# Attention block and mixture of experts on one core: the opening, unit 0 and unit 1 in another order

**Profiler page.** How to read it: one execution, slowest core, us unless ns; L and a number is a source line. 1 busy time by engine, 2 the same in 40 slices (tenths; PEclk the granted TensorE clock), 3 DMA queues, 4 the chain that set the end, 5 groups by cost and what they waited for, 6 DMA issues and landing times.

```text
span 2274.0 us, 34385 instructions
## 1 busy us (share of the span) xinstructions
PE 2172.6 (96%) x12890; PEld 1194.3 (53%) x12890; DVE 1634.9 (72%) x2864; ACT 1042.0 (46%) x2051; POOL 362.8 (16%) x334
## 2 busy tenths in 40 slices
PE   4899999999996889999999999999999999999997
PEld 1345455555463455564646556465555646556463
DVE  6398898898785778758758775875876687587441
ACT  4256676575443254434615534362552535255150
POOL 1014334334232101000010110101011010100101
PEclk7999999999998999999999999999999999999999
DMA  7759999576663534533544453454445355343201
GB/s 239 221 160 240 234 257 204 140 194 135 145 191 79 153 116 125 147 79 94 143 115 100 128 146 76 113 143 95 121 107 140 84 116 145 88 116 94 42 6 24
DMA packets 353064, 300.99 MB, mean 132 GB/s; under 512 B 242459, under 2 KB 242459, under 8 KB 352384
## 3 DMA queue, kind: packets, MB, share of 16 engines
q1 hardware_dynamic: 331136, 256.63, 41.2%
q0 software_dynamic: 21760, 42.14, 9.9%
HBM read 163.84 MB, written 93.01 MB: 113 GB/s over the span
## 4 chain that ended last, share of the span: by engine, by line
PE 86%; DVE 5%; DMA 3%; issue 2%; SPq 2%; ACT 1%; POOL 0%; another core or an unknown queue 0%; DVEq 0%; POOLq 0%; ACTq 0%
PE bank L1964 34%; PE bank L1907 28%; PE bank L1819 20%; DMA reg_d<-in_w 2%; PE bank L1896 1%; PE bank L1774 1%; PE bank L1741 1%; PE bank L1785 1%; DMA reg_e<-reg_e 1%; SPq L484 1%; SPq L476 1%; DVE wm L1481 0%; PE bank L1734 0%; DMA reg_d<-in_wmod 0%; DVE reg_e L1522 0%
## 5 line engine op out<-in xcount | busy, mean ns | idle before, releaser
L1964 PE MATMUL bank<-reg_b,reg_c 128*128 128x512 f16 x3840 | 833.6, 379 | 18.2 <-DVE reg_e L1442 17.2
L1964 PEld LDWEIGHTS bank<-reg_b,reg_c 128*128 128x128 f16 x3840 | 375.8, 98 | 470.8 <-DVE reg_e L1442 18.6
L1819 PE MATMUL bank<-reg_c 128*128 128x512 f16 x2304 | 511.4, 381 | 11.5 <-DMA reg_c<-reg_a 11.5
L1907 PE MATMUL bank<-reg_e,reg_a 128*128 128x320 f16 x2880 | 450.2, 300 | 8.1 <-DVE reg_e L1513 4.5
L1819 PEld LDWEIGHTS bank<-reg_c 128*128 128x128 f16 x2304 | 223.7, 98 | 274.9 <-issue 20.1
L1907 PEld LDWEIGHTS bank<-reg_e,reg_a 128*128 128x128 f16 x2880 | 281.7, 98 | 122.8 <-DVE reg_e L1513 4.8
L731 POOL DMA_INDIRECT out_dram<-reg_e,midx x80 | 139.9, 1749 | 1044.1 <-DVE reg_e L1446 933.0
L940 ACT ACTIVATE reg_e<-bank,b1s 128x320 f32<-128x320 f32 x120 | 63.2, 527 | 410.0 <-PE bank L1907 410.0
L1907 PE MATMUL bank<-reg_e,reg_d 128*128 128x320 f16 x1440 | 234.7, 301 | 8.2 <-DVE reg_e L1536 8.2
L1442 DVE SCALAR_TENSOR_TENSOR reg_e<-bank,inv,reg_e 128x512 f32<-128x512 f32 x80 | 59.8, 748 | 241.8 <-PE bank L1964 241.8
L1907 PEld LDWEIGHTS bank<-reg_e,reg_d 128*128 128x128 f16 x1440 | 140.3, 98 | 68.0 <-DVE reg_e L1536 9.2
(11 more groups left out here) (227 smaller groups left out, 2600.3 us busy)
## 6 DMA issues: line engine op xcount, KB each, us to landing
reg_d<-in_w SPq DMA_DIRECT2D x232, 512.0 KB, 4.4
slot_rows<-zrow SPq DMA_DIRECT2D x32, 516.0 KB, 5.1
reg_b<-in_x SPq DMA_DIRECT2D x16, 1024.0 KB, 7.6
out_dram<-reg_b SPq DMA_DIRECT2D x16, 1024.0 KB, 7.3
reg_d<-in_w SPq DMA_DIRECT2D x8, 1024.0 KB, 8.8
slot_rows<-zrow SPq DMA_DIRECT2D x32, 129.0 KB, 5.0
reg_d<-in_wmod SPq DMA_DIRECT2D x4, 1024.0 KB, 14.4
reg_e<-mod_rows SPq DMA_DIRECT2D x7, 512.0 KB, 9.6
```

The source lines that it names most:

```text
L1819: ins = mm(dst[:, :], wqs[:, ws, kc, e0:e0 + P], xns[:, j % 2, xs, kc, :], start=kc == 0 and xs == 0 and ws == 0, stop=kc == KC - 1 and ws ...
L1907: ins = mm(dst[:, 0:CAP], w[ws][:, c, p * P:(p + 1) * P], xs_of[:, KC * xs + 2 * i + c, j * CAP:(j + 1) * CAP], start=first and c == 0 and ...
L1964: ins = mm(bank_y[i % 2][:, :], hid[:, hs, hc, t * P:(t + 1) * P], w2s[:, ws, hc, :], start=k == 0 and hs == 0 and ws == 0, stop=k == HC - ...
```

**Starting point.**

- median of 3 runs: 2270.05 us (2268.99 to 2272.29)
- profiled execution: 2275.81 us, span 2274.0 us
- mean granted clock of TensorE: 0.982
- TensorE matmuls busy: 2172.6 us, 96% of the span
- VectorE busy: 1634.9 us, 72%
- ScalarE busy: 1042.0 us, 46%
- GpSimd busy: 362.8 us, 16%
- share of TensorE in the chain that ended last: 86%

**Computes.**

```python
mod = (silu(c) @ wmod).reshape(4, 6, 1, 512)          # six modulation vectors per batch
sa, ca, ga, sb, cb, gb = (mod[:, k] for k in range(6))
ga, gb = ((2 * (g >= 0) - 1) * maximum(abs(g), 0.25) for g in (ga, gb))
h = layernorm(x) * (1 + ca) + sa                       # x: 4 x 2048 x 512
q, kv, a = split(rmsnorm(h, gamma) @ w_qkva.T, 3)
x = x + ga * q * scan(s_t = sigmoid(a_t) * s_(t-1) + kv_t)
h = layernorm(x) * (1 + cb) + sb
# top 2 of 8 experts per token, capacity 320 per expert and batch, by order of arrival
buf[e, b, pos] = h[token]                              # 8 x 4 x 320 x 512
y = relu(buf @ W1[e] + b1[e]) @ W2[e] + b2[e]          # hidden 2048
x = x + gb * sum over kept choices of (p * y)
```

**Patch.** Opening: `mod_spread(1)` comes ahead of `mod_spread(0)`; all six `mod_mm` now stand ahead of block 0, two of them ahead of the maxima's transpose; two of VectorE's maxima of `wq` stand between the halves of `apply1`; `turn_x(0, 0)` no longer stands behind the wait for `s_modmm` and the loads of x blocks 2 and 3. The loads of expert 0's W1 and their maxima, scale and bias move back by one block or so (blocks 0 and 1 to blocks 1 and 2). Unit 0: the first W1 blocks for `sums` are brought ahead of the wait for the scatters; only the last of four casts in `sums_hi` still waits for them; `x_sums(1)` and `x_lo(1)` move from outputs 1 and 2 to outputs 3 and 4. Unit 1: all 16 maxima of expert 1 are spread over its slots, four slots apart (before: 4 at unit 0's last output, 12 in unit 1).

```diff
-MOD_BANK = {0: 6, 1: 5, 2: 2, 3: 3, 4: 4, 5: 5}
+MOD_BANK = {0: 6, 1: 5, 2: 2, 3: 3, 4: 4, 5: 1}
+MOD_DONE = {1: 1, 0: 2, 2: 5, 3: 6, 4: 7, 5: 8}
+ROW_DONE = {0: 3, 1: 4, 2: 5, 3: 6, 4: 7, 5: 8}
+W1_NEXT, W2_NEXT, W_GAP = 5, 38, 4
+HEAD_NEXT, TAIL_NEXT = 36, 52
@@ SyncE
+            load_wmod(1)
             load_wmod(0)
-            load_wmod(1)
...
-            sp.wait_ge(s_modmm, 5)
-            load_x(0, 2)
...
                 if i == 0:
                     for e in range(E):
                         fill(e, 0)
-                    sp.wait_ge(s_modmm, 6)
-                    load_x(0, 3)
-                    for c in (2, 3, 0, 1):
-                        sp.wait_ge(s_modmm, 8 if c < 2 else 6)
-                        sp.dma_start(stage[:, c, :], w1[0, c * P:(c + 1) * P, :]).then_inc(s_stg[c], 16)
-                    sp.dma_start(b1r[:, :], b1[0, :, :]).then_inc(s_b1, 16)
...
                 if has(i, 1):
                     turn_x(*rel(q, j, 1))
+                if i == 0:
+                    for c in range(4):
+                        sp.dma_start(stage[:, c, :], w1[0, c * P:(c + 1) * P, :]).then_inc(s_stg[c], 16)
+                    sp.dma_start(b1r[:, :], b1[0, :, :]).then_inc(s_b1, 16)
...
                 load_gb()
+                bring_w1(0, fill_w1(0), 0)
                 for k in range(2):
                     sp.wait_ge(s_send[k], 16 * 2 * TB * NB // 2)
                 sp.wait_ge(s_xt, 16)
                 load_unit(1, 1)
-                bring_w1(0, fill_w1(0), 0)
                 bring_w1(0, fill_w1(0), 1)
...
             turn_x(0, 0)
+            sp.wait_ge(s_modmm, MOD_DONE[5])
+            load_x(0, 2)
+            load_x(0, 3)
@@ ScalarE
             hi1(0)
+            mod_copy(0)
+            mod_copy(1)
...
-            for m in range(2, 5):
+            for m in range(2, 6):
                 mod_copy(m)
...
-                    if i == 0:
-                        for m in (5, 0, 1):
-                            mod_copy(m)
...
-                    act.wait_ge(s_xt, 32)
                 for k, (w, q) in enumerate(((w_s1, 3), (w_s3, 2), (w_s2, 0), (w_s4, 1))):
                     wait(act, s_ssum, 4 * (2 * e + f) + k + 1)
+                    if e == 0 and k == 3:
+                        for m in range(2):
+                            act.wait_ge(s_send[m], 16 * 2 * TB * NB // 2)
                     w_cast(w, q, f, s_shi)
...
                         sums_hi(0, 0)
+                        sums_hi(0, 1)
...
                         x_hi(v + 1)
-                    if u == 0 and e == 0:
-                        sums_hi(0, 1)
@@ VectorE
+            wq_max(0)
+            wq_max(1)
+            apply1(0, 0, 1)
+            wq_max(2)
+            wq_max(3)
...
                 if i == 1:
                     scales_done()
-                    for c in (0, 1):
+                if i == 2:
+                    for c in (2, 3):
                         w_max_quarter(0, 0, c)
                     w_scale_head(0, 0)
...
-                    for c in (2, 3):
+                if i == 1:
+                    for c in (0, 1):
                         w_max_quarter(0, 0, c)
-                if i == 1:
+                if i == 2:
                     pm_copy()
                     w_scale_tail(0, 0, 7)
                     b1_scale(0)
...
                     if u == 1 and e + 1 < E:
-                        if t % PERIOD == 2 and 1 <= t // PERIOD <= 8:
+                        if e > 0 and t % PERIOD == 2 and 1 <= t // PERIOD <= 8:
                             max_piece(e + 1, 1, t // PERIOD - 1)
-                        if e == 0 and t % PERIOD == 0 and 1 <= t // PERIOD <= 4:
-                            max_piece(1, 0, 3 + t // PERIOD)
-                        if e == 0 and t == 30:
-                            scale_head(1, 0)
-                        if e == 0 and t == 51:
-                            scale_tail(1, 0)
+                        if e == 0:
+                            if t >= W1_NEXT and (t - W1_NEXT) % W_GAP == 0 and (t - W1_NEXT) // W_GAP < 8:
+                                max_piece(1, 0, (t - W1_NEXT) // W_GAP)
+                            if t >= W2_NEXT and (t - W2_NEXT) % W_GAP == 0 and (t - W2_NEXT) // W_GAP < 8:
+                                max_piece(1, 1, (t - W2_NEXT) // W_GAP)
+                            if t == HEAD_NEXT:
+                                scale_head(1, 0)
+                            if t == TAIL_NEXT:
+                                scale_tail(1, 0)
...
                     if t == 1:
                         sums_lo(0, 0)
-                        x_sums(1)
                     if t == 2:
                         sums(0, 1)
-                        x_lo(1)
                     if t == 3:
                         sums_lo(0, 1)
+                        x_sums(1)
                     if t == 4:
-                        for k in range(4):
-                            max_piece(1, 0, k)
+                        x_lo(1)
@@ TensorE
+            mod_spread(1)
             mod_spread(0)
-            mod_spread(1)
+            mod_mm(0)
+            mod_mm(1)
...
-            for m in range(2, 5):
+            for m in range(2, 6):
+                if m == 5:
+                    pe.wait_ge(s_modc, 1)
                 mod_mm(m)
...
-                if n == 0 and c == 0 and kind == 2:
-                    pe.wait_ge(s_modc2, 3)
+                if n == 0 and c == 0 and kind == 1:
+                    pe.wait_ge(s_modc2, 6)
...
-                    if i == 0 and k == 2:
-                        mod_mm(5)
-                    if i == 0 and k == 4:
-                        mod_mm(0)
-                    if i == 0 and k == 6:
-                        pe.wait_ge(s_modc2, 4)
-                        mod_mm(1)
```

More of the change, by code:

```diff
@@ L490, in step @@
                         fill(e, 0)
-                    sp.wait_ge(s_modmm, 6)
-                    load_x(0, 3)
-                    for c in (2, 3, 0, 1):
-                        sp.wait_ge(s_modmm, 8 if c < 2 else 6)
-                        sp.dma_start(stage[:, c, :], w1[0, c * P:(c + 1) * P, :]).then_inc(s_stg[c], 16)
-                    sp.dma_start(b1r[:, :], b1[0, :, :]).then_inc(s_b1, 16)
                 if i == 1:
                     sp.wait_ge(s_dch, 14)
-                    sp.wait_ge(s_modc2, 6)
                     sp.dma_start(mod_rows[:, 0:2 * D], modr[0:B, 0:2 * D]).then_inc(s_modw, 16)
@@ L820, in _ @@
             stats1(0, 0)
-            act.wait_ge(s_modmm, 1)
+            act.wait_ge(s_modmm, MOD_DONE[0])
             a.activation(mods[:, 0, :], bank[0][:, :], ACT.Copy).then_inc(s_mod0, 1)
             def mod_copy(m):
-                act.wait_ge(s_modmm, {2: 3, 3: 4, 4: 5, 5: 6, 0: 7, 1: 8}[m])
+                act.wait_ge(s_modmm, ROW_DONE[m])
+                if m == 5:
+                    act.wait_ge(s_modc, 1)
                 a.activation(modr[0:B, m * D:(m + 1) * D], bank[MOD_BANK[m]][0:B, :], ACT.Copy,
@@ L1147, in _ @@
             v_.tensor_copy(silcb, silc[:, :, 0:1].to_broadcast([P, KC, P])).then_inc(s_silb, 1)
-            dve.wait_ge(s_modmm, 2)
+            dve.wait_ge(s_modmm, MOD_DONE[1])
             v_.tensor_scalar(mods[:, 1, :], bank[1][:, :], 1.0, None, ALU.add).then_inc(s_modc, 1)
@@ L1151, in _, with wq_max @@
             apply1(0, 0, 0)
-            apply1(0, 0, 1)
-            for c in range(KC):
+            def wq_max(c):
                 dve.wait_ge(s_wqraw[c], 16)
@@ L1178, in _ @@
             assert wlinks[0] == WQ_LINKS
-            dve.wait_ge(s_modc2, 1)
+            dve.wait_ge(s_modc2, 3)
             gate(2)
@@ L1182, in _ @@
             shc = modr[0:B, 6 * D:6 * D + 1]
-            dve.wait_ge(s_modc2, 3)
+            dve.wait_ge(s_modc2, 5)
             link(v_.tensor_reduce(mrow[0:B, 0:1], scb, AX, ALU.max, apply_absolute_value=True))
@@ L1346, in step @@
                 if i == 0:
-                    dve.wait_ge(s_modc2, 4)
+                    dve.wait_ge(s_modc2, 6)
                     gate(5)
@@ L1839, in step @@
                         turn_gate()
-                    if i == 0 and k == 2:
-                        mod_mm(5)
-                    if i == 0 and k == 4:
-                        mod_mm(0)
-                    if i == 0 and k == 6:
-                        pe.wait_ge(s_modc2, 4)
-                        mod_mm(1)
-                    if i == 1 and k == 9:
+                    if i == 2 and k == 9:
                         pe.wait_ge(s_wch, 7)
                         tr(bank[7][0:1, 384:512], wmx[:, 5:6], ident32[:, :]).then_inc(s_pmt, 1)
-                    if i == 1 and k == 11:
+                    if i == 2 and k == 11:
                         pe.wait_ge(s_pm, 1)
```

**Outcome.** Change in run time: -2.2%.

The changed kernel takes 2220.3 us (median of 4 runs, 2218.27 to 2222.36) against 2270.36 us: ratio 0.9779, 95% interval 0.9762 to 0.9796, faster by 50 us.

The account below looks back on a forecast made before the run. The prediction took TensorE to bound the kernel nearly everywhere, the change acting at three places where it does not; 28 - 4 + 15 + 18 = 57 us gave 2213 us, forecast as 2215 us, range 2201 to 2237.

Parts of the forecast that it names:

- Opening: Start of kernel: two modulation products fill TensorE's wait for the maxima, block 0 loses three; 28 us gained, 4 given back.
- Unit 0: Unit 0's outputs: weight blocks fetched ahead end output 2's 16.4 us wait, row sums cost perhaps 2 us; gain 15 us.
- Unit 1: Unit 1's first layer: spread maxima leave time for each fill, so 68.4 us falls to 50 us; gain 18 us.
- 28 and 4: Opening: block 1 starts near 88 instead of 116.3 us, 28 less; maxima moved into blocks 1 and 2 cost 4.
- some 2 us: Unit 0: the row sums at outputs 3 and 4 cost perhaps 2 us before unit 1.
- The way to slower: Blocks 1 and 2, units 1 and 2: overloaded VectorE and late expert 1 refills stall 60 us or more; slower 0.03.

**Why the prediction was right.**

It said 2215 us (2201 to 2237); the kernel takes 2220.3. The main cause is that TensorE no longer waits in three stretches for something that stood too late in another engine's fixed order: undone one at a time, the opening costs 23.9 us, the early fetch of weight blocks 15.9 and the spread maxima 9.8, together 49.6 of the 50.1 us measured. TensorE's idle time fell from 101.4 to 55.4 us. Each price is uncertain by some 2 us, because the kernel before ran 1 to 2 us slower beside the experiments than beside the first measurement. So the sum does not show that the three are independent, and the fetch and the maxima are not, as told under unit 1.

- *Opening: two products fill the wait for VectorE's maxima, attention starts near 48 us instead of 59, block 1 28 us earlier, of which 4 are given back.* Right in the net: 24 forecast, 26.0 between the traces, 23.9 in the timed runs. Attention starts at 46.2 us. The split rests on a misread row: 116.34 us was not the start of block 1 but its second group of turns, behind a wait of 5.2 us for row work that stood behind two of the maxima. This group comes 29.6 us earlier, block 1's first turns only 24.4 (107.52 to 83.12). Moving the maxima was as much a gain as a cost: block 1 fell from 41.2 to 32.8 us, block 2 rose from 35.5 to 41.3 and block 3 from 35.3 to 36.2. That 28 and 4 met the measured 29.6 and 3.6 is partly luck: the one held a gain in block 1 that the prediction did not name, the other was only the net cost behind it. The engine that gives back was named rightly: with the four maxima of expert 0's W1 cut to 64 of 2048 columns the kernel took 2212.7 us, 7.6 less, and block 2 fell from 41.3 to 34.9 us. The queue matters too: with its transposes held behind the last product once more, attention started at 56.1 us and the kernel took 2229.4 us. The order of the products was not put back alone. The Trainium skill, "VectorE: DVE Perf Modes", section "The perf-mode tier table (the rule you actually need)", gives `tensor_reduce` no faster mode for any type; the trace agrees as far as it goes, with 2.28 us for one maximum of 2048 f32 columns.
- *Unit 0: the 16.4 us for which output 2 waited until VectorE had taken output 0 go when the weight blocks are fetched ahead of the wait for the scatters; gain 15.* Right: with that one line put back the wait is 16.5 us and the kernel takes 2236.2 us, 15.9 more. That the row sums would then cost some 2 us ahead of unit 1 was too little (6.5 us). Their move has no price of its own: with them at outputs 1 and 2 again the kernel took 2221.4 us.
- *Unit 1: its first layer falls from 68.4 to 50 us when the maxima of expert 1's weights are spread, a gain of 18.* Here a term was mis-sized: the first layer fell even to 48.4 us, but the maxima's new places are worth 9.8. The step that failed took all that the 68.4 us had over 50 as the price of the old places. With the maxima back and the early fetch kept, the layer takes 63.1 us: four of VectorE's eight waits for refills, 5.4 us together, are gone with unit 0's changes; by the traces, sums that end earlier let the first refills start earlier. With the maxima spread and the fetch late the layer takes 48.6 us, so either cure takes these 5.3 us, and neither price holds them. Another 3.7 us go back in unit 1's own outputs (51.8 to 55.5 us), because maxima spread to slot 66 free the staging quarters later than maxima that end at slot 58; the prediction looked at the layer and not at who waits for the quarters next.
- *The way to slower: VectorE, overloaded in blocks 1 and 2 and in unit 1, stalls TensorE by 60 us or more.* It exists, and it is bounded: 7.6 us in the blocks (much of which was paid before too, in block 1) and 3.7 in unit 1's outputs.

The clock moved with the waits, and no run parts the two: 11.6 of the 57.6 us between the traces are TensorE's busy time. A mean below 1.00 mixes its two levels, 1.2 and 2.4 GHz. TensorE's granted clock was 0.77 from 0 to 60 us before, and 0.96 from 0 to 47 us after, when the two products keep it at work while VectorE takes the maxima. In unit 1's first layer it was 0.93 before, 0.91 with the maxima put back, and 0.97 after. At a granted clock of 1.00, the upper level, a group shows 72 matmuls of 512 columns in 15.56 us, 216 ns each; the Trainium skill, "TensorE: Matmul & The Clock Gate", section "Wait — 56ns, not 53.3ns?", gives 215.7 ns for the warm array, and this trace agrees.

**What to carry to other kernels.**

Where one engine is busy 96% of the span, look for the few stretches where it is not, and at each for what stands in front of the needed instruction in the other engine's or the queue's order: a prefetch behind an unrelated wait, or a reduction ahead of an output. The price of a move is read at both ends: work spread out to let its inputs land also frees its buffers later, and the next user pays. And before a sum of waits is taken from one trace, see how far that execution's own time lies above the median.

**What the runs showed that was not expected.**

- A stall and the lower clock behind it cost more together than the wait says. In the changed kernel TensorE waits 2.77 us for row work behind two maxima, and the next 12 matmuls take 4.44 us where those ahead of the wait took 2.75. The granted clock is 0.62 from 123.41 to 127.85 us, mostly the lower level, and 1.00 again from 128.90 us (TensorE's timeline, start us, us):

```profile
116.82 2.75 PE L1837 MATMUL bank<-reg_c 128*128 128x512 f16 x12
122.34 1.24 PE L1792 MATMUL bank<-ident,reg_e 128*128 128x128 f32 x8 [2.77 <-DVE reg_b L1113]
123.41 4.44 PE L1837 MATMUL bank<-reg_c 128*128 128x512 f16 x12
```

- From 691 to 705 us VectorE stands in two waits, 7.7 and 6.3 us, for unit 1's rows and for the second weight blocks. Neither place of the row sums, at unit 0's outputs 1 and 2 or at 3 and 4, uses that time: 2221.4 and 2220.3 us, the same within the spread of their runs.
